# A Mamba and FFN kernel: some drives of the scan move from PSUM to the state's slot in SBUF, and the ring of states grows from 5 to 8

## The chip, the cores and the metric

One Trainium2 chip, eight cores. Each core does four of the 32 sequences on its own; the program is the same on all. The time is that of the slowest core, in microseconds on the device. Engines in the profile: PE is TensorE (PEld its weight loads), DVE VectorE, ACT ScalarE, POOL GpSimd, SP the queue that issues most DMAs.

## The reference

For x of 512 tokens by 256 channels, per sequence:

```
xn  = layernorm(x)
xn2 = layernorm(xn) * ln_g + ln_b
xi, z = split(xn2 @ W_in)                        # 512 channels each
u   = silu(conv4(xi) + conv_b)                   # causal, per channel
dt, B, C = split(u @ W_xp);  delta = softplus(dt @ W_dt + dt_bias)
h[t] = h[t-1] * exp(delta[t] * A) + (delta[t] * u[t]) * B[t]     # 512 channels x 16 states
y[t] = sum over states of h[t] * C[t]
out = x + xn + ((y + u * D_skip) * silu(z)) @ W_out + (silu(xn @ Wg.T) * (xn @ Wu.T)) @ Wd.T
```

The weights Wg, Wu and Wd are integers times 1/127. All is float32.

## The kernel before, in words

A core works through its four sequences, called rows 0 to 3. The recurrence is cut into 32 steps a row, 128 in all, numbered g: four tiles of 128 channels, and in each eight pairs of states. One step handles 128 channels, two states and 512 tokens, that is 128 x 1024 elements, and takes one operation or two on each engine:

- ScalarE makes the decay exp(delta * A) in two activations (`decays`, line 911).
- The drive (delta * u) * B is a product of 128 x 1024, made by VectorE (`drives`, line 1077) or by GpSimd (`pool_drive`, line 1200).
- VectorE runs the scan over both states (`scan`, line 1107) into a slot of the ring `h`.
- GpSimd multiplies the slot by C, in place (`weigh`, line 1187).
- TensorE adds the slot up into `yT` in PSUM by eight transposes (`add_step`, line 700) and counts `summed`. The first step of a tile waits until VectorE has taken the sum of the tile before (`YGATE`).

`STEP_KINDS` says for each step where its drive and decay lie. `p`: GpSimd makes the drive, straight into the slot of `h` in SBUF, and the decay lies in `decay_p` in PSUM, of which there is one. `d`: VectorE makes the drive into `drive` in PSUM, of which there is one, and the decay lies in one of four slots of `decay` in SBUF. `s`, which the table before doesn't use: VectorE makes the drive into the slot of `h`, and the decay lies in `decay_p`. So a drive into PSUM waits for the scan of the last step with its drive in PSUM, a decay in `decay_p` for the scan of the last step of kind `p` or `s`, and whatever is written into a slot of `h` for the `summed` of the step that had the slot before, five steps earlier.

`DRIVE_SPOTS` says where in its engine's queue a drive is issued: a whole number n means behind scan n (or behind weighing n on GpSimd), a half n.5 ahead of scan n + 1. These tables and the four plans `FIRST_PLAN` to `LAST_PLAN` fix the order of each engine's queue. A plan gives for each other stage (norms, projections, the FFN's `GATE`, `UP` and `DOWN`, the output `OUT`, the turns of y) the step behind which each engine does its part. `DOWN` 2 and 3 and `OUT` 1 and 3 add into the same bank of PSUM, the second half of the row's output. TensorE's products for these stages go through two banks, `general`, each waiting until ScalarE or VectorE has read the one before.

Where several stages follow one step on ScalarE, they stand in its queue ahead of the next step's decay: behind the decay of step 23 come the SILU of the FFN (`FFNSILU`, 128 x 3072) and `DUP` 3, the copy of du into PSUM, which waits until the drives of the tile before are made.

The last slot of `h` also holds the first x at the start, so slot `H_RING - 1` waits until x is stored.

Of the kernel before, what the change touches and what calls it, by code (L numbers as in the profile page):

```python
# [27 lines left out]
BC_SLOTS = 8  # L28
H_RING = 5
DECAY_RING = 4  # L30
# [70 lines left out]
    ("DOWN", 0): (27.2, None, None, None), ("DOWN", 1): (30.4, None, None, None),  # L101
    ("DOWN", 2): (33.1, None, None, None), ("DOWN", 3): (36.4, None, None, None),
    ("YGATE", 0): (None, None, 11.5, None), ("YGATE", 1): (None, None, 16.9, None),
    ("YGATE", 2): (None, None, 26.2, None), ("YGATE", 3): (None, None, 33, None),
    ("TURN", 0): (10.1, 13.9, None, None), ("TURN", 1): (17.2, 22.5, None, None),
    ("TURN", 2): (27.2, 31.4, None, None), ("TURN", 3): (32.5, 35, None, None), ("OUT", 0): (32.1, None, None, None),
    ("OUT", 1): (35.5, None, None, None), ("OUT", 2): (36, None, 37.8, None), ("OUT", 3): (36.5, None, 39.8, None),
    ("DUP", 0): (None, 0.5, None, None), ("DUP", 1): (None, 8.4, None, None), ("DUP", 2): (None, 14.8, None, None),
# [31 lines left out]
    ("DOWN", 1): (32.3, None, None, None), ("DOWN", 2): (36.2, None, None, None),  # L140
    ("DOWN", 3): (38.9, None, None, None), ("YGATE", 0): (None, None, 10.9, None),
    ("YGATE", 1): (None, None, 18.4, None), ("YGATE", 2): (None, None, 26.9, None),
    ("YGATE", 3): (None, None, 33, None), ("TURN", 0): (8.2, 12.2, None, None), ("TURN", 1): (17.3, 22.4, None, None),
    ("TURN", 2): (32.2, 36.2, None, None), ("TURN", 3): (34.2, 38.3, None, None),
    ("OUT", 0): (33.4, None, None, None), ("OUT", 1): (37.5, None, None, None), ("OUT", 2): (37.1, None, 39.6, None),
    ("OUT", 3): (39.2, None, 42, None), ("DUP", 0): (None, -0.1, None, None), ("DUP", 1): (None, 5.8, None, None),
# [31 lines left out]
    ("DOWN", 0): (21.8, None, None, None), ("DOWN", 1): (24.2, None, None, None),  # L178
    ("DOWN", 2): (26.4, None, None, None), ("DOWN", 3): (35.2, None, None, None),
    ("YGATE", 0): (None, None, 10.3, None), ("YGATE", 1): (None, None, 18.4, None),  # L180
    ("YGATE", 2): (None, None, 25.7, None), ("YGATE", 3): (None, None, 34, None),
    ("TURN", 0): (12.6, 18.2, None, None), ("TURN", 1): (19.7, 23.5, None, None),
    ("TURN", 2): (24.4, 26.2, None, None), ("TURN", 3): (53.9, 52.2, None, None),
    ("OUT", 0): (25.8, None, None, None), ("OUT", 1): (29.3, None, None, None), ("OUT", 2): (59, None, 34, None),
    ("OUT", 3): (65, None, 40.8, None), ("DUP", 0): (None, 0.3, None, None), ("DUP", 1): (None, 7, None, None),
# [25 lines left out]
def banks_of(pe_stages, plans):  # L211
# [30 lines left out]
STEP_KINDS = [  # L242
    ["ddddpddd", "ddpddddp", "pdpddpdd", "ddpdpdpd"],
    ["pddpddpd", "dpddpddp", "dpddpddd", "ddpdpdpd"],
    ["dpdddpdp", "dpddpdpd", "ppdpdddp", "pdddpdpd"],
    ["dpddpddd", "pddpdpdd", "dddppdpd", "ddpdpddd"],
]
DRIVE_SPOTS = [
# [4 lines left out]
]  # L253


def mamba_ffn_rows(nc, x, vectors, w_in, w_xp, w_dt, w_out, w_gate, w_up, w_down, ident, rows_out, out):
# [65 lines left out]
    with ctx:  # L322
# [48 lines left out]
        decay = sb("decay", [P, DECAY_RING, 2, L])  # L371
        h = sb("h", [P, H_RING, 2, L])
        direct = sb("direct", [P, 2, L])
# [5 lines left out]
        RES = token_major(XHT[:, :, :])  # L379
        X_first = token_major(h[:, H_RING - 1, :, :])  # L380
        Zlate = XN[:, :, :].rearrange("p a b -> p (a b)").rearrange("p (c f) -> p c f", c=2)
# [20 lines left out]
        eye_in, vectors_in = sem("eye_in"), sem("vectors_in")  # L402
# [146 lines left out]
        def _(pe):  # L549
            def open_bank(name, i, row):  # L550

                bank, n = fill_at[name, i, row]
                if n > 1:
                    pe.wait_ge(drained[bank], n - 1)
                return general[bank], filled[bank]
# [17 lines left out]
            def stage(name, i, row):  # L573
                if name in ("LN", "LN2"):

                    bank, done = open_bank(name, i, row)
                    for t in range(TT):
# [104 lines left out]
            def add_step(b, s):  # L682
# [13 lines left out]
                for j in range(2):  # L696
                    if end and j:
                        pe.wait_ge(last_weighted, 1)
                    for t in range(TT):
                        last = pe.matmul(yT[:, t * P:(t + 1) * P], h[:, (STEPS * b + s) % H_RING, j, t * P:(t + 1) * P], eye[:, :],  # L700
                                         is_transpose=True, start=(pair == 0 and j == 0 and t == 0),
# [3 lines left out]
            for f in pe_stages.get(-1, []):  # L705
                if f == ("LN2", 0, 0):
                    pe.wait_ge(eye_in, 16)
                stage(*f)
# [231 lines left out]
        def _(dve):  # L940
# [110 lines left out]
            def drives(b, s):  # L1051
# [14 lines left out]
                if in_sbuf[g]:  # L1066
                    if g >= H_RING:
                        dve.wait_ge(summed, g - H_RING + 1)
                    elif g == H_RING - 1:
                        dve.wait_ge(spilled, 16)  # L1070
# [201 lines left out]
```

## Time and profile before

| | us |
|---|---|
| three runs | 500.74, 500.95, 502.37; median 500.95 |
| the profiled execution | 502.75 |
| its span on the slowest core, core 1 | 500.9 |
| spans of the eight cores | 494.6 to 500.9 |
| VectorE busy, core 1 | 464.3 |
| GpSimd busy | 422.9 |
| TensorE busy | 420.8 |
| ScalarE busy | 363.2 |

The span runs from the first to the last instruction of a core; the execution's own time is 1.85 us longer than the longest of them. Busy shares are means over stages that differ, and TensorE's clock isn't the same on all cores, so the list of cores belongs beside the page.

### The profile page before, as it was taken

How to read it: one execution, taken by the hardware profiler on the slowest of the kernel's cores; microseconds unless marked ns; L12 is line 12 of the kernel's file. 1: busy time of each engine (PE TensorE's matmuls, PEld its weight loads, DVE VectorE, ACT ScalarE, POOL GpSimd, SP SyncE). 2: the span in 40 equal slices, each digit the busy share in tenths (PEclk: the TensorE clock that was granted, in tenths of full speed). 3: DMA queues.
4: the chain of work that ended last, by engine and by line, in shares of the span. 5: the costliest groups of instructions: out<-in, count | busy, mean ns of one | idle time of the engine just before them, and what ended most of it. 6: DMA issues, size and time to landing. Idle time of an engine off the chain costs nothing. (4 is left out here: it accounts for less than half of the span.)

```text
span 500.9 us, 6316 instructions; the slowest of 8 cores (494.6 to 500.9 us)
## 1 busy us (share of the span) xinstructions
PE 420.8 (84%) x2184; PEld 299.5 (60%) x2184; DVE 464.3 (93%) x368; ACT 363.2 (73%) x542; POOL 422.9 (84%) x197
## 2 busy tenths in 40 slices
PE   7978958897989897798888979798887897978886
PEld 6335746575547874484457856557455785545774
DVE  4777999999989999999999999999999999999994
ACT  3689999598988487598949668768889733676330
POOL 2007998589899899969799999999999999999981
PEclk9999998899989898999999999989999988999999
DMA  7668301001498200101176400100388301000001
GB/s 188 201 169 307 135 0 42 1 2 43 101 271 282 103 21 1 43 2 42 21 272 266 177 22 22 43 1 0 64 262 283 127 22 54 10 1 1 1 0 42
DMA packets 16799, 45.63 MB, mean 91 GB/s; under 512 B 1264, under 2 KB 11376, under 8 KB 12928
## 3 DMA queue, kind: packets, MB, share of 16 engines
q1 hardware_dynamic: 16480, 44.98, 28.2%
q8 instruction: 17, 0.28, 0.2%
q10 hardware_dynamic: 288, 0.26, 0.2%
q14 instruction: 14, 0.11, 0.1%
HBM read 39.99 MB, written 5.24 MB: 90 GB/s over the span
## 5 line engine op out<-in xcount | busy, mean ns | idle before, releaser
L1187 POOL TENSOR_TENSOR h<-h,BC 128x1024 f32<-128x1024 f32 x128 | 299.8, 2365 | 52.7 <-ACT BC L835 31.3
L1107 DVE TENSOR_TENSOR_SCAN h<-decay,drive 128x1024 f32<-128x1024 f32 x83 | 188.8, 2275 | 1.2
L700 PE MATMUL y_du<-eye,h 128*128 128x128 f32 x1024 | 135.9, 281 | 20.8 <-POOL h L1187 12.0
L700 PEld LDWEIGHTS y_du<-eye,h 128*128 128x128 f32 x1024 | 120.6, 145 | 51.9 <-issue 25.2
L911 ACT ACTIVATE decay<-DELTA,negA 128x511 f32<-128x511 f32 x170 | 111.8, 711 | 1.7 <-DVE h L1107 1.6
L1077 DVE TENSOR_TENSOR drive<-y_du,BC 128x1024 f32<-128x1024 f32 x83 | 102.1, 1230 | 10.0 <-DMA BC<-rows_out 2.5
L1107 DVE TENSOR_TENSOR_SCAN h<-decay_p,h 128x1024 f32<-128x1024 f32 x43 | 98.0, 2279 | 0.4 <-ACT decay_p L911 0.3
L911 ACT ACTIVATE decay_p<-DELTA,negA 128x511 f32<-128x511 f32 x86 | 55.7, 681 | 23.4 <-DVE h L1107 22.7
L1200 POOL TENSOR_TENSOR h<-YGT,BC 128x1024 f32<-128x1024 f32 x23 | 54.6, 2374 | 7.7 <-PE y_du L700 7.7
L728 ACT ACT_TABLE_LOAD x46 | 59.0, 1283 | 2.5 <-PEq L1268 1.7
L561 PE MATMUL general<-XNT,W_u 128*128 128x512 f32 x96 | 47.4, 622 | 8.0 <-DVE HG L1010 4.9
L561 PE MATMUL general<-XNT,W_g 128*128 128x512 f32 x96 | 47.4, 624 | 5.5 <-DVE XHT L1049 3.1
L568 PE MATMUL general<-W_d,HG 128*128 128x256 f32 x192 | 45.3, 388 | 3.8 <-DVE HG L1010 2.6
L1200 POOL TENSOR_TENSOR h<-XC,BC 128x1024 f32<-128x1024 f32 x20 | 47.5, 2373 | 0.0
L568 PEld LDWEIGHTS general<-W_d,HG 128*128 128x128 f32 x192 | 36.3, 195 | 9.7 <-issue 3.6
L588 PE MATMUL general<-XHT,W_in 128*128 128x512 f32 x56 | 30.6, 690 | 6.8 <-DVE CPRE L994 4.3
L994 DVE SCALAR_TENSOR_TENSOR CPRE<-general,vecs,CPRE 128x511 f32<-128x511 f32 (+2 forms) x42 | 30.8, 744 | 5.9 <-ACT CPRE L785 4.9
L599 PE MATMUL general<-W_in,XHT 128*128 128x128 f32 x256 | 32.0, 280 | 2.9 <-DVE CPRE L994 2.1
L561 PEld LDWEIGHTS general<-XNT,W_u 128*128 128x128 f32 x96 | 17.1, 195 | 27.1 <-issue 13.5
L599 PEld LDWEIGHTS general<-W_in,XHT 128*128 128x128 f32 x256 | 30.1, 193 | 4.7 <-issue 4.5
L568 PE MATMUL general<-W_out,YGT 128*128 128x256 f32 x128 | 30.0, 381 | 0.3 <-ACT YGT L888 0.3
L561 PEld LDWEIGHTS general<-XNT,W_g 128*128 128x128 f32 x96 | 17.4, 197 | 21.3 <-issue 14.0
(101 smaller groups left out, 408.2 us busy)
## 6 DMA issues: line engine op xcount, KB each, us to landing
BC<-rows_out SPq DMA_DIRECT2D x30, 1024.0 KB, 6.4
XHT<-out SPq DMA_DIRECT2D x4, 512.0 KB, 3.8
out<-XHT SPq DMA_DIRECT2D x8, 256.0 KB, 2.2
CPRE<-x SPq DMA_DIRECT2D x3, 512.0 KB, 7.4
out<-CPRE SPq DMA_DIRECT2D x3, 512.0 KB, 3.0
W_in<-w_in SPq DMA_DIRECT2D x2, 512.0 KB, 9.6
rows_out<-xp_rows SPq DMA_DIRECT2D x8, 128.0 KB, 3.6
HG<-w_gate SPq DMA_DIRECT2D x1, 768.0 KB, 9.5
```

What stands on the lines that cost most here:

```text
L561: last = pe.matmul(bank[0:w.shape[-1], :], w, moving(c), start=(c == 0), stop=(c == tiles - 1))
L568: last = pe.matmul(bank[:, t * D:(t + 1) * D], moving(c)[:, (2 * half + t) * P:(2 * half + t + 1) * P], weight(c), start=(start and c == t ...
L588: last = pe.matmul(bank[:, :], W_in[:, c, i * P:(i + 1) * P], XHT[:, c, :], start=(c == 0), stop=(c == KD - 1))
L599: last = pe.matmul(bank[:, t * P:(t + 1) * P], XHT[:, c, t * P:(t + 1) * P], W_in[:, c, DI + i * P:DI + (i + 1) * P], start=(c == 0), stop ...
L700: last = pe.matmul(yT[:, t * P:(t + 1) * P], h[:, (STEPS * b + s) % H_RING, j, t * P:(t + 1) * P], eye[:, :], is_transpose=True, start=(pa ...
L728: act.preload_act_table_set(needed)
L911: last = nc.scalar.activation(place[:, j, 1:L], DELTA[:, tile, 1:L], ACT.Exp, scale=negA[:, tile, n:n + 1])
L994: nc.vector.scalar_tensor_tensor(out=CPRE[:, i, j:L], in0=bank[:, 0:L - j], scalar=taps[:, i, K - 1 - j:K - j], in1=CPRE[:, i, j:L], op0=A ...
L1077: nc.vector.tensor_tensor(made, du_from.to_broadcast([P, 2, L]), b_from, ALU.mult).then_inc(drive_made, 1)
L1107: nc.vector.tensor_tensor_scan(h[:, g % H_RING, :, :].rearrange("p a b -> p (a b)"), decayed.rearrange("p a b -> p (a b)"), driven.rearran ...
L1187: nc.gpsimd.tensor_tensor(hs, hs, BC[:, n, 2:2 + hs.shape[1], :], ALU.mult).then_inc(weighted, 1)
L1200: nc.gpsimd.tensor_tensor(h[:, g % H_RING, :, :], du(tile).to_broadcast([P, 2, L]), BC[:, n, 0:2, :], ALU.mult).then_inc(pool_drive_made, 1)
```

## The change

Three things change. The ring `h` has 8 slots in place of 5. In the tables twelve steps of kind `d` become `s` (the short description of the change says fifteen; the tables have twelve: steps 6, 12, 23, 25, 34, 67, 102, 106, 111, 113, 120 and 126), with new places for drives around them. And in the plans of rows 1 to 3 the stages `DOWN` 3 and `OUT` 1 trade places on TensorE. The wait for the identity matrix moves into the stage that uses it first.

```diff
...
-H_RING = 5
+H_RING = 8
...
-    ("DOWN", 2): (33.1, None, None, None), ("DOWN", 3): (36.4, None, None, None),
+    ("DOWN", 2): (33.1, None, None, None), ("DOWN", 3): (35.5, None, None, None),
-    ("OUT", 1): (35.5, None, None, None), ("OUT", 2): (36, None, 37.8, None), ("OUT", 3): (36.5, None, 39.8, None),
+    ("OUT", 1): (36.4, None, None, None), ("OUT", 2): (36, None, 37.8, None), ("OUT", 3): (36.5, None, 39.8, None),
...
-    ("DOWN", 3): (38.9, None, None, None), ("YGATE", 0): (None, None, 10.9, None),
+    ("DOWN", 3): (37.5, None, None, None), ("YGATE", 0): (None, None, 10.9, None),
-    ("OUT", 0): (33.4, None, None, None), ("OUT", 1): (37.5, None, None, None), ("OUT", 2): (37.1, None, 39.6, None),
+    ("OUT", 0): (33.4, None, None, None), ("OUT", 1): (38.9, None, None, None), ("OUT", 2): (37.1, None, 39.6, None),
...
-    ("DOWN", 2): (26.4, None, None, None), ("DOWN", 3): (35.2, None, None, None),
+    ("DOWN", 2): (26.4, None, None, None), ("DOWN", 3): (29.3, None, None, None),
-    ("OUT", 0): (25.8, None, None, None), ("OUT", 1): (29.3, None, None, None), ("OUT", 2): (59, None, 34, None),
+    ("OUT", 0): (25.8, None, None, None), ("OUT", 1): (35.2, None, None, None), ("OUT", 2): (59, None, 34, None),
...
 STEP_KINDS = [
-    ["ddddpddd", "ddpddddp", "pdpddpdd", "ddpdpdpd"],
-    ["pddpddpd", "dpddpddp", "dpddpddd", "ddpdpdpd"],
-    ["dpdddpdp", "dpddpdpd", "ppdpdddp", "pdddpdpd"],
-    ["dpddpddd", "pddpdpdd", "dddppdpd", "ddpdpddd"],
+    ["ddddpdsd", "ddpdsddp", "pdpddpds", "dspdpdpd"],
+    ["pdspddpd", "dpddpddp", "dpddpddd", "ddpdpdpd"],
+    ["dpdsdpdp", "dpddpdpd", "ppdpdddp", "pdddpdpd"],
+    ["dpddpdsd", "pdspdpds", "dsdppdpd", "sdpdpdsd"],
 DRIVE_SPOTS = [
-    [[-1, 0, 1, 2, 1, 3.5, 5, 6], [7, 8, 7, 9.5, 11, 12, 13, 12], [13, 15.5, 15, 17.5, 19, 18, 20.5, 22], [23, 24, 23, 25.5, 25, 27.5, 27, 29.5]],
-    [[-3, -0.5, 1, 0, 2.5, 4, 3, 5.5], [7, 6, 8.5, 10, 9, 11.5, 13, 12], [14.5, 14, 16.5, 18, 17, 19.5, 21, 22], [23, 24, 23, 25.5, 25, 27.5, 27, 29.5]],
-    [[-1, -2, 0.5, 2, 3, 2, 4.5, 4], [6.5, 6, 8.5, 10, 9, 11.5, 11, 13.5], [13, 14, 16.5, 16, 18.5, 20, 21, 20], [21, 23.5, 25, 26, 25, 27.5, 27, 29.5]],
-    [[-1, -2, 0.5, 2, 1, 3.5, 5, 6], [5, 7.5, 9, 8, 10.5, 10, 12.5, 14], [15, 16, 17, 16, 17, 19.5, 19, 21.5], [23, 24, 23, 25.5, 25, 27.5, 29, 30]],
+    [[-1, 0, 1, 2, 1, 4, 5, 6], [7, 8, 7, 10, 10.5, 12, 13, 12], [13, 15.5, 15, 17.5, 19, 18, 21, 21.5], [23, 23.5, 23, 25.5, 25, 27.5, 27, 29.5]],
+    [[-3, 0, 0.5, 0, 2.5, 4, 3, 5.5], [7, 6, 8.5, 10, 9, 11.5, 13, 12], [14.5, 14, 16.5, 18, 17, 19.5, 21, 22], [23, 24, 23, 25.5, 25, 27.5, 27, 29.5]],
+    [[-1, -2, 1, 2, 3, 2, 4.5, 4], [6.5, 6, 8.5, 10, 9, 11.5, 11, 13.5], [13, 14, 16.5, 16, 18.5, 20, 21, 20], [21, 23.5, 25, 26, 25, 27.5, 27, 29.5]],
+    [[-1, -2, 0.5, 2, 1, 4, 4.5, 6], [5, 8, 8.5, 8, 10.5, 10, 13, 13.5], [15, 15.5, 17, 16, 17, 19.5, 19, 22], [23, 24, 23, 25.5, 25, 28, 28.5, 30]],
...
             def stage(name, i, row):
                 if name in ("LN", "LN2"):
+                    if name == "LN2" and row == 0:
+                        pe.wait_ge(eye_in, 16)
                     bank, done = open_bank(name, i, row)
...
             for f in pe_stages.get(-1, []):
-                if f == ("LN2", 0, 0):
-                    pe.wait_ge(eye_in, 16)
```

## Rows read from the trace of the kernel before

**Rows 1.** The page: busy time of each engine of core 1.
```profile
PE 420.8 (84%) x2184; PEld 299.5 (60%) x2184; DVE 464.3 (93%) x368; ACT 363.2 (73%) x542; POOL 422.9 (84%) x197
```

**Rows 2.** Waits of VectorE, core 1: us in total, times, longest.
```profile
DVE drive L1077 <- DMA BC<-rows_out: 2.5, 1, 2.5
DVE HG L1010 <- PE general L561: 2.0, 1, 2.0
```

**Rows 3.** The cores: span and mean granted clock of TensorE.
```profile
core 1: 500.9 us, clock 0.963
...
core 6: 500.8 us, clock 0.844
```

**Rows 4.** Timeline of VectorE, core 1: start us, us, line, operation.
```profile
66.45 1.23 DVE L1077 TENSOR_TENSOR drive<-y_du,BC 128x1024 f32<-128x1024 f32 x1
67.71 2.29 DVE L1107 TENSOR_TENSOR_SCAN h<-decay,drive 128x1024 f32<-128x1024 f32 x1
70.11 1.23 DVE L1077 TENSOR_TENSOR drive<-y_du,BC 128x1024 f32<-128x1024 f32 x1
71.25 2.28 DVE L1107 TENSOR_TENSOR_SCAN h<-decay_p,h 128x1024 f32<-128x1024 f32 x1
73.44 0.67 DVE L1042 TENSOR_TENSOR YGT<-y_du,Z 128x512 f32<-128x512 f32 x1
```

**Rows 5.** Groups by line and form: busy us, mean ns, idle before.
```profile
L1107 DVE TENSOR_TENSOR_SCAN h<-decay,drive 128x1024 f32<-128x1024 f32 x83 | 188.8, 2275 | 1.2
...
L911 ACT ACTIVATE decay<-DELTA,negA 128x511 f32<-128x511 f32 x170 | 111.8, 711 | 1.7 <-DVE h L1107 1.6
L1077 DVE TENSOR_TENSOR drive<-y_du,BC 128x1024 f32<-128x1024 f32 x83 | 102.1, 1230 | 10.0 <-DMA BC<-rows_out 2.5 <-DVE h L1107 0.5 <-ACT y_du L861 0.3
L1107 DVE TENSOR_TENSOR_SCAN h<-decay_p,h 128x1024 f32<-128x1024 f32 x43 | 98.0, 2279 | 0.4 <-ACT decay_p L911 0.3
...
L911 ACT ACTIVATE decay_p<-DELTA,negA 128x511 f32<-128x511 f32 x86 | 55.7, 681 | 23.4 <-DVE h L1107 22.7 <-DVE decay_p L1082 0.5
```

**Rows 6.** Core 1, stretches: length, busy PE, PEld, DVE, ACT, POOL, clock, DMA.
```profile
100.00:150.00 50.00, 42.91 (x221) 28.08 (x220) 46.91 (x35) 46.81 (x59) 45.68 (x21) 0.97 0.37 103
253.30:344.10 90.80, 77.22 (x436) 57.70 (x435) 88.82 (x69) 66.41 (x110) 90.05 (x41) 0.98 0.27 100
```

**Rows 7.** Timelines of ScalarE and VectorE, core 1, steps 20 to 27.
```profile
114.69 1.32 ACT L911 ACTIVATE decay<-DELTA,negA 128x511 f32<-128x511 f32 x2
...
121.77 0.60 ACT L861 ACTIVATE y_du<-YGT 128x512 f32<-128x512 f32 x1 [1.68 <-DVE drive L1077]
...
135.28 1.33 ACT L911 ACTIVATE decay<-DELTA,negA 128x511 f32<-128x511 f32 x2
...
112.36 2.29 DVE L1107 TENSOR_TENSOR_SCAN h<-decay,drive 128x1024 f32<-128x1024 f32 x1
...
137.15 2.28 DVE L1107 TENSOR_TENSOR_SCAN h<-decay,drive 128x1024 f32<-128x1024 f32 x1
```

**Rows 8.** Timeline of VectorE, core 6: scans 13 and 111, `UP` 4.
```profile
79.29 2.29 DVE L1107 TENSOR_TENSOR_SCAN h<-decay,drive 128x1024 f32<-128x1024 f32 x1 [0.69 <-ACT decay L911]
...
432.56 2.29 DVE L1107 TENSOR_TENSOR_SCAN h<-decay,drive 128x1024 f32<-128x1024 f32 x1 [0.94 <-PE y_du L700]
...
456.26 0.66 DVE L1010 TENSOR_TENSOR HG<-general,HG 128x512 f32<-128x512 f32 x1
```

**Rows 9.** Waits of GpSimd, core 1.
```profile
POOL h L1200 <- PE y_du L700: 7.7, 3, 6.0
```

**Rows 10.** The same stretch of core 6, then core 1; TensorE, core 6.
```profile
419.00:461.00 42.00, 40.88 (x164) 25.98 (x164) 40.47 (x29) 27.05 (x39) 40.19 (x20) 0.78 0.06 19
...
419.00:461.00 42.00, 34.89 (x164) 21.92 (x164) 41.37 (x29) 27.08 (x41) 41.81 (x19) 0.96 0.06 19
...
452.96 4.38 PE L561 MATMUL general<-XNT,W_u 128*128 128x512 f32 x8
```

**Rows 11.** Waits of ScalarE, core 1.
```profile
ACT decay_p L911 <- DVE h L1107: 22.7, 10, 4.2
```

## The prediction

> **What bounds the kernel now.** The page comes first. VectorE is busy for 464.3 of 500.9 us, GpSimd for 422.9, ScalarE for 363.2 [rows 1]. The list of VectorE's waits then says where the other 36.6 us are: after 50 us the longest ahead of the tail is 2.0 us [rows 2]. So from 50 to 491 us the kernel is VectorE's queue, and what isn't busy there is small gaps between its own instructions. Two of the cores decide the end, on different dies: core 1 (500.9 us, clock 0.963) and core 6 (500.8 us, clock 0.844) [rows 3]; I follow both.
>
> The timeline of VectorE shows the gaps [rows 4]. The scan at 71.25 is followed 2.19 us later by an independent operation. The scan at 67.71 is followed 2.40 us later by the drive that overwrites the one PSUM buffer `drive` which this scan read. So a drive that has to wait for the scan just ahead costs 0.21 us more. The drive at 66.45 is followed by its own scan 1.26 us later, the drive at 70.11 by another step's scan 1.14 us later: 0.12 us more when the scan needs the drive just issued.
>
> **What the change does to these gaps.** Twelve letters of the tables go from `d` to `s`. An `s` drive writes h's slot, so it no longer waits for the last PSUM scan, and nine of the twelve are issued ahead of the scan in front of their own; the drives before them move by half a step. Written out from the tables with VectorE's stages in between, the queue has 63 drives right behind the scan that they wait for, and 35 scans right behind their own drive. After the change it has 34 and 26. That is 29 x 0.21 = 6.1 us and 9 x 0.12 = 1.1 us, 7.2 us in all. By places: steps 3 to 31 have 10 and 2 of them (2.3 us), steps 31 to 35 2 and 1 (0.54), steps 64 to 68 3 and 0 (0.63), steps 99 to 127 14 and 6 (3.7).
>
> The operations themselves keep their price. The scan takes 2275 ns with the decay in SBUF and the drive in PSUM, and 2279 ns the other way about; the decay activations take 711 ns into SBUF and 681 into PSUM [rows 5]. A drive into SBUF isn't in the trace. The nearest row is the 1230 ns into PSUM, and the most that a change of memory makes in these rows is ScalarE's 30 ns. I take 1230, as the scan hardly changes, and keep 30 ns either way: 0.4 us over twelve, up or down.
>
> **What the collar on ScalarE costs.** A step of kind `s` has its decay in `decay_p`, of which there is one, so ScalarE may write it only once the scan of the SBUF step before is over; before, it ran up to four PSUM steps ahead. ScalarE's queue is in order, so everything behind that decay waits too. I went through each of the twelve places with the rows of both engines.
>
> Steps 20 to 30 are the bad place. ScalarE is busy for 46.8 of 50 us there [rows 6]. Step 23's decay started at 114.69 [rows 7]. Now it has to wait for scan 21, which follows scan 20 (112.36) directly and is over 2.19 + 2.28 us after it: start 116.9. Behind it are a table load, the SILU of the FFN and the copy of du, which at present waits 1.68 us for drive 23. All this starts 2.2 us later, less 0.1 that the decay into PSUM is shorter, so the wait is used up and the chain is 0.43 us late from the copy (121.77) on. It stays busy as far as the third softplus. Scan 27 at 137.15 had 0.54 us to spare on its decay (135.28 + 1.33), so it gains 0.1 at most. Then TensorE waits for that softplus to free the bank of the last `UP`, and VectorE already waits 2.0 us for that product [rows 2]. So these steps don't give their 1.1 us but lose 0.4.
>
> Steps 3 to 19: on core 6 scan 13 waits 0.69 us for ScalarE's decay [rows 8]. ScalarE there is busy from the start on, and VectorE has no say in when it arrives. I take 0 for core 6: what VectorE gains ahead of scan 13 is waited away, and what it may lose by taking scan 4 ahead of drive 5 (at most 1.1 us, the drive's place in the queue) mostly too. On core 1 that swap fills a wait of 2.5 us for the load of BC [rows 2]; some 0.8 us stay there.
>
> Steps 31 to 35: scan 34, one result stage, drive 36 and then scan 35. Decay 35 (two activations, under 1.4 us with the wake-up) fits under these 1.7 us of VectorE (0.6 and 1.14), with 0.2 to spare: 0.54 gained.
>
> Steps 64 to 68: GpSimd is busy for 90.05 of the 90.8 us from 253.3 [rows 6], and scan 78, near 319 us, follows its drive at once. What VectorE gains here it gives back there. With a ring of 8 the drive at 253.33 needn't wait 0.41 us for the sums [rows 9], so 0.1 is left.
>
> Steps 99 to 127: on core 6 TensorE is busy for 40.88 of the 42 us from 419, at a granted clock of 0.78, where core 1 has 34.89 at 0.96 [rows 10]. Step 111's decay now waits for scan 109, so the copies of the gates behind it come 1 us later, and TensorE, which needs their banks, can't deliver the `UP` products sooner than now. `UP` 4 is through half of 4.38 us after 452.96, at 455.15, and VectorE takes it at 456.26 [rows 8, 10]: 1.1 us of room, of which I leave 0.8 after the later gates. So of 3.7 us core 6 keeps 0.7 up to step 104, 0.8 to step 118, and 0.9 after it: 2.4. The ring of 8 removes its wait of 0.94 us for the sums at step 111 [rows 8], but that falls into the same room. On core 1 GpSimd is full in that stretch (41.81 of 42), and I leave it 0.5 of the 3.7: 3.2.
>
> The ring of 8 costs 12 KB of SBUF a partition and nothing in time; the waits it eases on GpSimd (7.7 us in three, one of 6.0) [rows 9] lie beside VectorE's work. The exchange of `DOWN` 3 and `OUT` 1 puts as many matmuls of one shape in either place, 0. The wait on the identity is one more instruction at the start, under work that waits for x: 0.
>
> **The sum** for core 6: 0 - 0.4 + 0.54 + 0.1 + 2.4 = 2.64 us, say 2.7. For core 1: 0.8 - 0.4 + 0.54 + 0.1 + 3.2 = 4.2. The slower core then has 498.1 us of span. The profiled execution took 502.75 us for its 500.9; the runs without a profile have a median of 500.95, so I take the gain off that: **498.2 us**.
>
> **A rule that speaks against it.** That independent neighbours follow each other 0.12 to 0.21 us sooner is read from [rows 4]. The Trainium skill ("VectorE: DVE Perf Modes", The DRAIN you can't avoid) says that the next operation doesn't start until the pipe is empty, and that a semaphore after each costs nothing more. By it the first term would be 0 and not 7.2 us. The trace doesn't agree: 2.40 against 2.19 us for scans of one shape.
>
> **The rivals.**
> 1. The gaps close and nothing gives it back: 500.95 - 7.2 = 493.8. For it: VectorE is the bound on every core. Against it: 0.54 us of room at scan 27 and a full TensorE on one die. Chance 0.14, for 493 to 495.8.
> 2. All is swallowed: ScalarE's chain in row 0 and TensorE on the die with the low clock take what is left, 499.5 to 502.4. It decides if `UP` 4 and 5 come 0.8 us later than I have them, and scan 35 loses its 0.1 us of slack. Chance 0.17. The same time comes out if the gaps are drawn out by the pipe and not by the wait, so that the rows' difference moves to other neighbours; that is the mechanism of the rule above, and I give it 0.03 of its own, as the rows contradict it.
> 3. Slower, by the collar alone: ScalarE's present waits for a scan ahead of `decay_p` are 22.7 us in 10, 2.3 each, the longest 4.2 [rows 11]. Between 100 and 150 us three decays get such a wait newly or nearer (23, 25 and 26), against 3.2 us of idle time there [rows 6]. At 2.3 each ScalarE is 3.7 us late, at 4.2 it is 9.4 late, where I have 0.4. Less the 3.0 us gained elsewhere that is 501.6 or 507.3. It decides once each wait is over 2.6 us. Chance 0.12, for 502.5 to 507.3.
> 4. The forecast, 495.8 to 499.4: chance 0.54.
>
> **How the numbers follow.** 0.3% is 1.5 us, about what a measurement of this kernel tells from no change. Faster is rival 1 and the forecast: 0.68; within 0.3% 0.20; slower 0.12. The range takes in the forecast, most of rival 2 and the upper part of rival 1: 495.0 to 501.5. The drive's 0.4 us either way lies inside it. Gains alone, the forecast's own range is 495.8 to 499.4.
>
> **What the profile of the changed kernel would show.** VectorE's busy time stays at 464 within 1 us, and the span falls. Scan to next drive is 2.19 us at the changed places (right), or 2.40 (the rule is right). Step 23's decay starts behind scan 21, and VectorE waits for ScalarE at scan 27, and over 2 us for `UP` 5. GpSimd's waits for TensorE (7.7 us) are gone. In 420 to 460 us the cores of the die with the low clock show TensorE full and VectorE waiting for `HG`'s products, which core 1 doesn't. I am wrong if scan 27 starts as early as VectorE's queue allows, if core 6 keeps all 3.7 us of the last row, or if scans 26, 35 or 107 wait for `decay_p` by more than 0.3 us.

## The result, and the profile after

The changed kernel takes 497.67 us (median of four runs, 497.37 to 498.07), the kernel before beside it 501.66 us (four runs, 500.74 to 502.49). The ratio is 0.9906, with a 95% interval of 0.9883 to 0.9929: faster, by 4.7 us of 501.66 by this ratio, and by 4.0 us between the two medians. The forecast was 498.2 us, a gain of 2.7 us on the median of 500.95 that the kernel before had in three runs; with the fourth run it is 501.66. So 0.7 us of the nearness of 498.2 to 497.67 is luck: the gain itself was forecast 1.3 to 2.0 us too small.

The profiled execution took 497.53 us. Page and cores of it, to be held against [rows 1, 3]; the page is of core 2, the slowest:

```profile
PE 453.2 (91%) x2184; PEld 325.8 (66%) x2184; DVE 461.1 (93%) x368; ACT 363.1 (73%) x542; POOL 422.9 (85%) x197
```

```profile
core 1: 494.8 us, clock 0.920
core 2: 495.6 us, clock 0.873
...
core 6: 495.3 us, clock 0.920
```

The span of the slowest core fell from 500.9 to 495.6. GpSimd and ScalarE are busy as long as before. VectorE's busy time fell by 3.2 us, though the number of its instructions is the same and each takes what it took, to within 0.02 us. The timeline below explains this: two neighbours that needn't wait for each other overlap by 0.08 to 0.09 us (a scan of 2.27 us is followed after 2.18), and overlapping time counts once.

The timeline of VectorE on core 1 from scan 20 on (start, duration) shows the new order at steps 21 to 23. It answers to the lines of [rows 4, 7]:

```profile
109.49 1.23 DVE L1077 TENSOR_TENSOR drive<-y_du,BC 128x1024 f32<-128x1024 f32 x1
110.76 2.29 DVE L1107 TENSOR_TENSOR_SCAN h<-decay,drive 128x1024 f32<-128x1024 f32 x1
112.96 2.27 DVE L1107 TENSOR_TENSOR_SCAN h<-decay_p,h 128x1024 f32<-128x1024 f32 x1
115.14 1.21 DVE L1077 TENSOR_TENSOR drive<-y_du,BC 128x1024 f32<-128x1024 f32 x1
116.26 1.22 DVE L1077 TENSOR_TENSOR h<-y_du,BC 128x1024 f32<-128x1024 f32 x1
117.39 2.28 DVE L1107 TENSOR_TENSOR_SCAN h<-decay,drive 128x1024 f32<-128x1024 f32 x1
119.58 2.27 DVE L1107 TENSOR_TENSOR_SCAN h<-decay_p,h 128x1024 f32<-128x1024 f32 x1
...
135.20 0.69 DVE L1010 TENSOR_TENSOR HG<-general,HG 128x512 f32<-128x512 f32 x1 [1.41 <-PE general L561]
135.81 2.28 DVE L1107 TENSOR_TENSOR_SCAN h<-decay,drive 128x1024 f32<-128x1024 f32 x1
```

Drive 22 starts 2.18 us after scan 21, where a drive that has to wait for its scan starts 2.40 us after it. The drive of step 23, written to `h`, starts 1.12 us after drive 22, and scan 22 starts 1.13 us after that. The last two lines are the product `UP` 2 and scan 27: the wait of 1.41 us is in front of the product, and scan 27 itself waits for nothing.

VectorE's groups by form on core 1, beside [rows 5]:

```profile
L1107 DVE TENSOR_TENSOR_SCAN h<-decay,drive 128x1024 f32<-128x1024 f32 x71 | 161.6, 2276 | 1.6 <-DVE drive L1077 0.8
L1107 DVE TENSOR_TENSOR_SCAN h<-decay_p,h 128x1024 f32<-128x1024 f32 x55 | 125.3, 2277 | 4.2 <-ACT decay_p L911 2.2 <-POOL h L1200 1.9
L1077 DVE TENSOR_TENSOR drive<-y_du,BC 128x1024 f32<-128x1024 f32 x71 | 86.9, 1223 | 3.9 <-ACT y_du L861 0.3
...
L1077 DVE TENSOR_TENSOR h<-y_du,BC 128x1024 f32<-128x1024 f32 x12 | 14.5, 1212 | 0.0
```

The scans take 2276 and 2277 ns as before. A drive into SBUF takes 1212 ns, 18 less than the 1230 I had taken: 0.2 us over twelve. The idle time ahead of the PSUM drives fell from 10.0 to 3.9 us. GpSimd's waits for TensorE ahead of its drives [rows 9] are gone from core 1's list, and ScalarE waits longer for scans ahead of `decay_p` [rows 11]:

```profile
ACT decay_p L911 <- DVE h L1107: 37.2, 20, 5.0
```

Where the time came from is read best from the starts of the scans. Each number below is the time from one scan's start to another's, the mean over the eight cores of one profiled execution; "before" and "changed" are the two kernels, and the columns behind them are experiments told below.

```
scans      before  changed  ring 8  all but  last row  row 0   old     five
                            only    ring 8   only      back    places  more
3 to 20     67.84    67.61   68.59    67.79    68.18    67.76   68.53   67.87
20 to 31    38.55    38.78   38.48    39.15    38.50    38.43   40.82   38.69
31 to 36    15.51    14.89   15.51    14.95    15.51    14.89   15.26   16.01
36 to 64   104.00   103.98  103.98   103.98   103.99   103.98  103.97  111.87
64 to 71    26.02    25.32   25.33    25.42    25.33    25.39   25.31   25.31
71 to 78    22.04    22.69   22.59    22.34    22.24    22.27   22.65   22.17
78 to 99    75.87    75.82   75.82    75.74    75.79    75.89   75.74   80.15
99 to 127   93.76    90.07   93.51    93.58    90.15    89.97   92.87   89.65
3 to 127   443.58   439.15  443.81   442.94   439.68   438.59  445.14  451.71
```

The gain is 4.43 us on the mean core, and 3.69 of it lie between scans 99 and 127. Scans 3 to 20 can't be read closely: they took 66.8 to 69.9 us on single cores, in all these kernels alike. For small differences in the whole the timed ratios count.

TensorE's clock has to be read beside these means. From scan 99 to 127 the kernel before took 93.50 to 93.67 us on six cores, whether their mean granted clock there was 0.95 to 0.96 or 0.85, and 94.4 to 94.5 on cores 6 and 5 (0.85). The changed kernel took 89.66 us on the cores with 0.96 to 0.98, 90.31 on those with 0.94 and 90.64 on those with 0.81. So the gain is 3.8 us at the high clock and 2.9 at the low one, or 3.8 against a core like 6.

### The profile page after: what moved, and what is told of

It is laid out like the page before. It is cut to its first block, busy times and chain, and to the rows that moved or that the text cites. A ratio compares the mean times of both kernels' runs of the same rounds, so it can differ in the third digit from the quotient of the medians.

```text
span 495.6 us, 6317 instructions; the slowest of 8 cores (492.7 to 495.6 us)
## 1 busy us (share of the span) xinstructions
PE 453.2 (91%) x2184; PEld 325.8 (66%) x2184; DVE 461.1 (93%) x368; ACT 363.1 (73%) x542; POOL 422.9 (85%) x197
## 4 chain that ended last, share of the span: by engine, by line
PE 31%; DVE 22%; POOL 13%; ACT 11%; issue 11%; DVEq 0%; POOLq 0%; ACTq 0%
DVE h L1107 15%; PE y_du L702 10%; PE general L568 9%; POOL h L1187 8%; PE general L561 6%; POOL h L1200 4%; DVE drive L1077 3%; ACT L728 3%; DVE CPRE L994 3%; ACT decay_p L911 3%; PE general L601 2%; PE general L590 2%; ACT decay L911 2%; PE general L614 1%; POOL YGT L1176 1%
## 5 line engine op out<-in xcount | busy, mean ns | idle before, releaser
L1107 DVE TENSOR_TENSOR_SCAN h<-decay,drive 128x1024 f32<-128x1024 f32 x71 | 161.6, 2276 | 1.2 <-DVE drive L1077 0.4
L702 PEld LDWEIGHTS y_du<-eye,h 128*128 128x128 f32 x1024 | 131.7, 153 | 39.7 <-issue 29.6
L702 PE MATMUL y_du<-eye,h 128*128 128x128 f32 x1024 | 146.1, 297 | 7.9 <-DVE YGT L1042 5.2
L1107 DVE TENSOR_TENSOR_SCAN h<-decay_p,h 128x1024 f32<-128x1024 f32 x55 | 125.2, 2277 | 3.9 <-POOL h L1200 2.8
L911 ACT ACTIVATE decay<-DELTA,negA 128x511 f32<-128x511 f32 x146 | 96.3, 711 | 1.3 <-DVE h L1107 1.2
L911 ACT ACTIVATE decay_p<-DELTA,negA 128x511 f32<-128x511 f32 x110 | 71.3, 681 | 33.4 <-DVE h L1107 33.2
L1077 DVE TENSOR_TENSOR drive<-y_du,BC 128x1024 f32<-128x1024 f32 x71 | 86.8, 1223 | 3.9 <-ACT y_du L861 0.3
L561 PE MATMUL general<-XNT,W_u 128*128 128x512 f32 x96 | 52.9, 689 | 0.6 <-ACT DELTA L846 0.6
L568 PE MATMUL general<-W_d,HG 128*128 128x256 f32 x192 | 51.1, 424 | 1.9 <-DVE HG L1010 1.4
L568 PE MATMUL general<-W_out,YGT 128*128 128x256 f32 x128 | 34.3, 423 | 0.2 <-ACT YGT L888 0.2
```

Of the source, the lines that this page charges most:

```text
L561: last = pe.matmul(bank[0:w.shape[-1], :], w, moving(c), start=(c == 0), stop=(c == tiles - 1))
L568: last = pe.matmul(bank[:, t * D:(t + 1) * D], moving(c)[:, (2 * half + t) * P:(2 * half + t + 1) * P], weight(c), start=(start and c == t ...
L911: last = nc.scalar.activation(place[:, j, 1:L], DELTA[:, tile, 1:L], ACT.Exp, scale=negA[:, tile, n:n + 1])
L1077: nc.vector.tensor_tensor(made, du_from.to_broadcast([P, 2, L]), b_from, ALU.mult).then_inc(drive_made, 1)
L1107: nc.vector.tensor_tensor_scan(h[:, g % H_RING, :, :].rearrange("p a b -> p (a b)"), decayed.rearrange("p a b -> p (a b)"), driven.rearran ...
```

## The experiments

**The ring alone.**

The kernel before, with

```diff
-H_RING = 5
+H_RING = 8
```

> The kernel before with a ring of 8 states and nothing else changed. The gaps theory (as predicted: the gain is VectorE's shorter gaps, and the ring is free and useless) expects at most 0.1 us: 0.999 to 1.001 of before, scans 71, 78 and 111 starting as far from scan 3 as before. The ring theory (GpSimd's wait of 0.41 to 1.19 us for the sums at its drive near 253 us is what makes scan 71 late, and its wait of 1.06 us near 444 us makes scan 111 late on cores 5 and 6) expects GpSimd's waits for TensorE ahead of its drives to vanish, VectorE's wait of 0.6 us ahead of scan 71 to vanish, and that of 0.94 to 1.03 us ahead of scan 111 too: 0.7 us earlier at scan 78 on most cores, 1.5 to 1.7 us in all on cores 5 and 6, a ratio near 0.998.

Measured: 0.9997 of before (0.9981 to 1.0013). The waits went as the ring theory says, the time as the gaps theory says. The stretch from scan 64 to 71 got 0.69 us shorter on the mean core. This depends on TensorE's clock: at 0.81 it took 26.2 us with the ring of 5 (six cores before) and 25.4 with the ring of 8 (cores 4 and 5 here), at 1.00 it took 25.4 and 25.3. The 1 us ahead of scan 111 on cores 5 and 6 is gone too (scans 99 to 127 in 93.5 us there, 94.5 and 94.4 before), but that isn't shown to be the ring's: only cores at 0.81 waited there before, and here every core had 0.96 or more from scan 111 on. From scan 71 to 78 the mean core lost 0.55 us again, and what is left, some 0.4 us, is below what the timed runs tell. How GpSimd holds scan 71 is seen on core 6 of the kernel before, in the timelines of GpSimd, ScalarE and VectorE:

```profile
290.71 1.66 POOL L1158 TENSOR_TENSOR rstd<-norm_in,power 128x8 f32<-128x8 f32 x1
...
292.40 0.21 ACT L745 ACTIVATE neg_rstd<-rstd 128x8 f32<-128x8 f32 x1 [2.67 <-POOL rstd L1158]
...
293.45 1.28 ACT L911 ACTIVATE decay_p<-DELTA,negA 128x511 f32<-128x511 f32 x2
...
294.82 2.29 DVE L1107 TENSOR_TENSOR_SCAN h<-decay_p,h 128x1024 f32<-128x1024 f32 x1 [0.60 <-ACT decay_p L911]
```

The inverse deviation waits for its turn in GpSimd's queue, ScalarE waits for it, and decay 71 stands behind that. With the ring of 8 GpSimd's drive near 250 us no longer waits for the sums, its whole queue is earlier, and so is scan 71.

**All but the ring.**

The changed kernel, with

```diff
-H_RING = 8
+H_RING = 5
```

> The changed kernel with the ring of 5 put back. The gaps theory expects all of the gain to stay: 0.990 to 0.992 of before, and 0 to 0.1 us from the changed kernel. The ring theory expects the stretch from scan 64 to scan 78 to gain nothing (the changed kernel keeps up to 0.9 us there on core 2), GpSimd to wait for the sums near 253 us again, and at scan 111 some of the 3.7 us of the last row to be waited away: 1 to 2 us slower than the changed kernel. By the rule that a neighbour's independence saves nothing, the gain would be the ring's and fall away wholly here: ratio 1.000.

Measured: 0.9991 of before (0.9971 to 1.0012). Nearly all of the gain is gone. That is the number which the rule against independence gives, but not for its reason: the other stretches are within 0.4 us of the changed kernel (64 to 71, too, as all eight cores had the clock of 1.00 there), and the last row is back at 93.58 us by one single wait. VectorE's timeline on core 2:

```profile
420.80 2.26 DVE L1107 TENSOR_TENSOR_SCAN h<-decay_p,h 128x1024 f32<-128x1024 f32 x1
422.98 1.21 DVE L1077 TENSOR_TENSOR drive<-y_du,BC 128x1024 f32<-128x1024 f32 x1
427.93 1.23 DVE L1077 TENSOR_TENSOR h<-y_du,BC 128x1024 f32<-128x1024 f32 x1 [3.74 <-PE y_du L702]
429.07 2.28 DVE L1107 TENSOR_TENSOR_SCAN h<-decay,drive 128x1024 f32<-128x1024 f32 x1
```

The third line is the drive of step 111. It is issued ahead of scan 110 and writes a slot of `h`. In a ring of 5 that slot still holds state 106, and the sums that read it are not done. The timelines of GpSimd and TensorE show why they are late: the first of these two weighings, that of state 106, is over near 422.4, but twelve gate products stand ahead of the sums in TensorE's queue.

```profile
420.07 4.70 POOL L1187 TENSOR_TENSOR h<-h,BC 128x1024 f32<-128x1024 f32 x2
```

```profile
420.59 3.60 PE L561 MATMUL general<-XNT,W_g 128*128 128x512 f32 x8
424.96 1.98 PE L561 MATMUL general<-XNT,W_g 128*128 128x512 f32 x4 [0.77 <-ACT HG L721]
426.78 1.04 PE L702 MATMUL y_du<-eye,h 128*128 128x128 f32 x8
```

A drive into PSUM had no such condition; its scan had it, a drive and a scan later. So the ring is not an extra of this change. It is what lets an SBUF drive be issued early.

**The ring of 5, without step 111.**

The changed kernel; the strings and numbers are those of steps 104 to 111.

```diff
-H_RING = 8
+H_RING = 5
-"pdspdpds"
+"pdspdpdd"
-[5, 8, 8.5, 8, 10.5, 10, 13, 13.5]
+[5, 8, 8.5, 8, 10.5, 10, 12.5, 14]
```

> The changed kernel with the ring of 5, and with step 111 alone a PSUM drive again at its old place (drive 110 too). With a ring of 5 and all twelve, drive 111, issued ahead of scan 110, waited 3.74 us for the sums of step 106, which had the same slot. If that one wait is all that the ring is worth, this kernel has lost only it: 0.991 to 0.993 of before, scan 105 to scan 113 in 24.5 to 25.8 us against 28.1 to 28.5. If the ring of 8 does more than that for VectorE (scan 71, GpSimd's drives), it stays over 0.995.

Measured: 0.9945 (0.9927 to 0.9963), between the two. Scans 105 to 113 took 26.4 us on the mean core, 0.6 over the upper end. On core 2 the next SBUF drive, that of step 113, waits in its place:

```profile
432.98 1.22 DVE L1077 TENSOR_TENSOR h<-y_du,BC 128x1024 f32<-128x1024 f32 x1 [1.32 <-PE y_du L702]
```

So it isn't one unlucky wait: with step 111 back, the next SBUF drive meets the same limit. The other four of the row (102, 106, 120 and 126) wait for nothing with a ring of 5.

**A ring of 6.**

The changed kernel, with

```diff
-H_RING = 8
+H_RING = 6
```

> The changed kernel with a ring of 6. The slot of step 111 is then last used by step 105 where drive 111 is made, one step of sums earlier than with 5; GpSimd takes 2.3 us a step, and 2.3 more for a drive of its own in between, so drive 111 should wait 3.74 - 2.3 = 1.4 us or nothing. One wait theory: 0.991 to 0.994, 0 to 1.5 us slower than the changed kernel. If all eight states are needed, it is near 0.997.

Measured: 0.9915 (0.9894 to 0.9935), within the intervals level with the change. Scans 99 to 127 took 89.66 us. One more slot carries the gain; the last two do nothing here.

**The last row alone.**

The changed kernel with the first three rows of both tables as before. The kinds of them:

```diff
-    ["ddddpdsd", "ddpdsddp", "pdpddpds", "dspdpdpd"],
-    ["pdspddpd", "dpddpddp", "dpddpddd", "ddpdpdpd"],
-    ["dpdsdpdp", "dpddpdpd", "ppdpdddp", "pdddpdpd"],
+    ["ddddpddd", "ddpddddp", "pdpddpdd", "ddpdpdpd"],
+    ["pddpddpd", "dpddpddp", "dpddpddd", "ddpdpdpd"],
+    ["dpdddpdp", "dpddpdpd", "ppdpdddp", "pdddpdpd"],
```

> The changed kernel with kinds and places of the first three rows (steps 0 to 95) put back, so only the seven steps 99 to 127 that became SBUF drives, the ring of 8 and the exchange of the two products stay. The gaps theory expects scan 99 to scan 127 to shrink by 3.7 us on cores whose TensorE has the high clock there and by 2.9 on those with the low one, and the whole to be 2.5 to 3.7 us faster than before (0.9925 to 0.995). The rival that the early rows carry the gain (through the first 12 steps or the ring) expects under 1.5 us here (over 0.997).

Measured: 0.9929 (0.9907 to 0.9951). Scans 99 to 127 took 90.15 us on the mean core, as in the changed kernel. They took 89.66 on the four cores of one die (clock 0.96 to 1.00) and 90.64 on the other (0.81). This is three quarters of the gain, with six of the twelve steps (102, 106, 111, 113, 120 and 126; the expectation counts one too many). The stretch 64 to 71 gets its 0.7 us here too, without the SBUF drive 67: where TensorE's clock was low before, it is the ring's.

**Steps 20 to 31, and all of row 0, as before.**

The changed kernel, steps 16 to 31, with

```diff
-"pdpddpds", "dspdpdpd"
+"pdpddpdd", "ddpdpdpd"
-[13, 15.5, 15, 17.5, 19, 18, 21, 21.5], [23, 23.5, 23, 25.5,
+[13, 15.5, 15, 17.5, 19, 18, 20.5, 22], [23, 24, 23, 25.5,
```

and then with steps 0 to 15 as before, too:

```diff
-"ddddpdsd", "ddpdsddp"
+"ddddpddd", "ddpddddp"
-[[-1, 0, 1, 2, 1, 4, 5, 6], [7, 8, 7, 10, 10.5, 12, 13, 12],
+[[-1, 0, 1, 2, 1, 3.5, 5, 6], [7, 8, 7, 9.5, 11, 12, 13, 12],
```

> The changed kernel with steps 22 to 25 of row 0 as before (23 and 25 are PSUM drives again, at their old places). My predicted collar on ScalarE (decay 23 waits for scan 21 and makes everything behind it late, a loss of 0.4 us where 1.1 were to be had) expects scan 20 to scan 31 to take 38.4 us as before, against 38.8 in the changed kernel: 0.35 us faster than the changed kernel, VectorE's wait of 1.4 us ahead of the product at scan 27 down to 0.1. The TensorE theory (its queue is full at the low clock from scan 20 to scan 27, so nothing is gained or lost there whatever ScalarE does) expects scan 20 to scan 27 to stay within 0.1 us of 25.0 either way, and the whole within 0.3 us of the changed kernel.

> The changed kernel with all of row 0 (steps 0 to 31: SBUF drives 6, 12, 23 and 25, and scan 4 ahead of drive 5) as before. By my prediction these steps give 0 on core 6, 0.8 on core 1 up to step 20 and -0.4 after it; by the stretches of the runs so far, scan 20 to scan 31 took 38.55 us on the mean core before and 38.77 after. So this kernel should be level with the changed one: 0.989 to 0.992 of before. If the 10 drives and 2 scans of row 0 count with their 2.3 us, it is 0.995.

Measured: 0.9906 (0.9876 to 0.9936) with steps 22 to 25 back, and 0.9906 (0.9891 to 0.9921) with all of row 0 back. Both are level with the change. On the four cores of the second die the first one took 38.43 us from scan 20 to 31, where every core of the changed kernel took 38.77 or 38.78: the collar costs 0.35 us. (The first die had another clock here and lies between 38.0 and 39.6.) But scans 20 to 27 took 24.96 us there, 25.05 in the changed kernel and 24.95 on the six cores before that had the same clock of 0.81. So at this clock nothing was to be had up to scan 27, as the rival of the full TensorE says. The stretch of the changed kernel that answers to the first line of [rows 6], core 1:

```profile
100.00:150.00 50.00, 49.08 (x222) 33.58 (x221) 47.54 (x34) 46.05 (x58) 43.42 (x20) 0.81 0.38 123
```

TensorE, at a granted clock of 0.81, is busy for 49.08 of 50 us (core 1 before, in [rows 6], had 0.97 here). But the gain also vanishes where TensorE isn't full. On core 2 of the run with all but the ring the clock was 1.00, TensorE was busy for 20.04 of the 24.68 us from scan 20 to 27, and VectorE still waited for `UP` 2, whose products waited for the softplus on ScalarE (VectorE's and TensorE's timelines):

```profile
132.97 0.69 DVE L1010 TENSOR_TENSOR HG<-general,HG 128x512 f32<-128x512 f32 x1 [0.99 <-PE general L561]
...
130.95 1.98 PE L561 MATMUL general<-XNT,W_u 128*128 128x512 f32 x4 [0.41 <-ACT DELTA L846]
```

At that clock cores with the old kinds and places took 24.8 us, so 0.1 was to be had, and it is ScalarE's queue, which the prediction named, that takes the gain. Row 0's four SBUF drives could be left out of the change.

**Drive 5 ahead of scan 4 again.**

The changed kernel, with

```diff
-[[-1, 0, 1, 2, 1, 4, 5, 6],
+[[-1, 0, 1, 2, 1, 3.5, 5, 6],
```

> The changed kernel with drive 5 ahead of scan 4 again. Scan 3 to scan 7 took 14.95 to 17.09 us on the eight cores before and 15.7 to 16.7 after, so the swap should be worth nothing on the mean core: 0.989 to 0.992. If the swap is what fills the wait for BC and carries the slowest core, this is 1 us slower than the changed kernel (0.993).

Measured: 0.9918 (0.9904 to 0.9933), level with the change within the intervals. The 0.6 us between the two ratios could be there or not; this run doesn't tell.

**The exchange of `DOWN` 3 and `OUT` 1 alone.**

The kernel before, and in the other two plans alike:

```diff
-("DOWN", 3): (36.4, None, None, None),
+("DOWN", 3): (35.5, None, None, None),
-("OUT", 1): (35.5, None, None, None),
+("OUT", 1): (36.4, None, None, None),
```

> The kernel before with only the exchange of the products DOWN 3 and OUT 1 in the plans of rows 2 to 4 of the program. My prediction: 0, so 0.999 to 1.001. If the exchange makes GpSimd's du of the last row or the gates early or late, a stretch from scan 90 on changes by over 0.2 us.

Measured: 1.0000 (0.9990 to 1.0011). No stretch moved by over 0.2 us.

**The kinds without the places.**

The changed kernel with all four rows of `DRIVE_SPOTS` as before; of the first row:

```diff
-[[-1, 0, 1, 2, 1, 4, 5, 6], [7, 8, 7, 10, 10.5, 12, 13, 12], [13, 15.5, 15, 17.5, 19, 18, 21, 21.5], [23, 23.5, 23,
+[[-1, 0, 1, 2, 1, 3.5, 5, 6], [7, 8, 7, 9.5, 11, 12, 13, 12], [13, 15.5, 15, 17.5, 19, 18, 20.5, 22], [23, 24, 23,
```

> The changed kernel with every drive at its place of before: the twelve are written to SBUF, but nine of them stay behind the scan ahead of their own. Of the 29 drives that no longer stand behind the scan they wait for, 21 are left, and of the 9 scans that no longer stand behind their own drive, none. In scans 99 to 127 it is 11 and 0: 93.5 us of before should become 93.5 - 11 x 0.21 = 91.2, where the changed kernel has 89.7 to 90.6; the whole 0.993 to 0.996. If what matters is only that a drive lies in SBUF, this equals the changed kernel (0.991); if only the order matters, it equals before (1.000).

Measured: 1.0052 (1.0029 to 1.0074), slower than before, which no theory had. On core 3 the last row took 91.08 us, near the 91.2 expected. On cores 0 and 1, at a clock of 0.80, it took 95.0, and from scan 20 to 31 the mean core lost 2.3 us. The timelines of VectorE and ScalarE on core 0:

```profile
126.44 2.29 DVE L1107 TENSOR_TENSOR_SCAN h<-decay,drive 128x1024 f32<-128x1024 f32 x1 [1.47 <-ACT decay L911]
```

```profile
117.85 1.30 ACT L911 ACTIVATE decay_p<-DELTA,negA 128x511 f32<-128x511 f32 x2 [1.83 <-DVE h L1107]
119.16 1.28 ACT L728 ACT_TABLE_LOAD   x1
120.46 2.77 ACT L882 ACTIVATE HG<-HG 128x3072 f32<-128x3072 f32 x1
123.13 0.58 ACT L861 ACTIVATE y_du<-YGT 128x512 f32<-128x512 f32 x1
123.73 1.28 ACT L728 ACT_TABLE_LOAD   x1
125.02 1.33 ACT L911 ACTIVATE decay<-DELTA,negA 128x511 f32<-128x511 f32 x2
```

Decay 23 waits 1.83 us for scan 21, and decay 24, the fifth instruction behind it, comes 1.47 us late for scan 24. In the changed kernel (core 1) decay 23 waits less:

```profile
115.26 1.30 ACT L911 ACTIVATE decay_p<-DELTA,negA 128x511 f32<-128x511 f32 x2 [0.48 <-DVE h L1107]
```

There scan 21 stands ahead of drive 22, and so frees `decay_p` a drive's length earlier. That is the second use of the moves by half a step, and I had counted the gaps alone. In the last row core 0 waits 1.44 us for the sums and later 1.53 us for `FFNSILU` on ScalarE; which decay started that chain wasn't followed.

**Five SBUF drives more.**

The changed kernel; the lines are the kinds of steps 32 to 95 and, of the places, those of steps 32 to 47:

```diff
-    ["pdspddpd", "dpddpddp", "dpddpddd", "ddpdpdpd"],
-    ["dpdsdpdp", "dpddpdpd", "ppdpdddp", "pdddpdpd"],
+    ["pdspdspd", "dpdspddp", "dpddpdsd", "ddpdpdpd"],
+    ["dpdsdpdp", "dpddpdpd", "ppdpdsdp", "pdsdpdpd"],
-    [[-3, 0, 0.5, 0, 2.5, 4, 3, 5.5], [7, 6, 8.5, 10, 9, 11.5, 13, 12],
+    [[-3, 0, 0.5, 0, 2.5, 3.5, 3, 5.5], [7, 6, 9, 9.5, 9, 11.5, 13, 12],
```

> The changed kernel with five more SBUF drives, at steps 37, 43, 54, 85 and 90, with drives 42, 53, 84 and 89 moved half a step as in the change. The gaps theory counts 11 fewer drives behind the scan they wait for and 3 fewer scans behind their own drive: 11 x 0.21 + 3 x 0.12 = 2.7 us, of which 1.7 us (7 and 2, scans 36 to 55) lie where no engine but VectorE is full: the stretch from scan 36 to 64 should fall from 104.0 to 102.3 us, the whole to 0.985 to 0.988 of before. The collar theory (the decay of a step that needs the one decay_p right after has to wait) expects scans 38, 44 or 92 to wait for decay_p and the kernel to come out level with the changed one or slower.

Measured: 1.0195 (1.0169 to 1.0220). The kernel is slower, as the collar theory allowed, and by more than it asked for: scans 36 to 64 took 111.87 us in place of 103.98. Two timelines of core 2, VectorE and ScalarE, around steps 40 to 43:

```profile
178.57 1.23 DVE L1077 TENSOR_TENSOR drive<-y_du,BC 128x1024 f32<-128x1024 f32 x1 [1.85 <-ACT y_du L861]
184.90 2.29 DVE L1107 TENSOR_TENSOR_SCAN h<-decay_p,h 128x1024 f32<-128x1024 f32 x1 [2.31 <-POOL h L1200]
```

```profile
187.22 1.30 ACT L911 ACTIVATE decay_p<-DELTA,negA 128x511 f32<-128x511 f32 x2 [3.77 <-DVE h L1107]
188.46 0.57 ACT L721 ACTIVATE HG<-general 128x512 f32<-128x512 f32 x1
188.94 0.71 ACT L871 ACTIVATE direct<-XC,vecs 128x512 f32<-128x512 f32 x1
193.84 1.30 ACT L911 ACTIVATE decay_p<-DELTA,negA 128x511 f32<-128x511 f32 x2 [4.19 <-DVE h L1107]
```

Drive 40 waits for its copy of du from ScalarE, and scan 41 for GpSimd's drive. Then ScalarE stands still for 3.77 and 4.19 us ahead of decays 43 and 44, and the copies of the gates behind them start that much later. The scans that wait aren't the ones expected (38, 44 or 92): on core 2 scan 46 waits 2.87 us for its decay in SBUF, scan 47 0.40 us and scan 87 3.90 us for `decay_p`. Only a part of VectorE's waits (5.2 us in three) names `decay_p`; that the others come from what is queued behind it is read from the order of the queues, and wasn't shown wait by wait. None of the three stretches with these steps (31 to 36, 36 to 64, 78 to 99) got shorter. How each single step would do wasn't tried.

## Why the prediction held, and where it didn't

**The gaps: right.** Neighbours that don't depend on each other follow some 0.2 us sooner behind a scan and 0.12 behind a drive, wherever the change made them so. Steps 31 to 36, with nothing else around, gave 0.62 us for the 0.54 counted, and the last row 3.84 at the high clock for the 3.7 counted. The Trainium skill ("VectorE: DVE Perf Modes", The DRAIN you can't avoid) says that "the semaphore costs nothing extra here", and taken alone that would have this term at 0. The trace doesn't agree for these scans and drives: 2.18 us from scan to drive without the dependence, 2.36 to 2.42 with it. The same section also says that "A next op that is not held starts earlier", which the prediction left out; with that sentence the trace agrees, as 2.18 us is less than the scan's own 2.27.

**Steps 20 to 31: right in size, one place off.** -0.4 foreseen, -0.23 on the mean core and -0.34 on six of eight. Decay 23 starts behind scan 21, as said. But VectorE's wait is ahead of `UP` 2, not at scan 27, and only 0.47 us are left ahead of `UP` 5. On core 1, at clock 0.81, the softplus that frees the bank of `UP` 2 ended at 132.71 us and TensorE came out of its own full queue at 132.89; at 1.00 the softplus alone was the limit. So the chain over ScalarE was right in kind, and at the low clock TensorE stands beside it as a second limit, which the prediction had not named for these steps.

**Steps 64 to 78: nothing is left, as foreseen, but by another way.** I wrote that the ring would give back a wait of 0.41 us near 253 us. That was core 1's, at a clock of 1.00; on core 2, at 0.81, the same drive waited longer.

```profile
251.32 2.37 POOL L1200 TENSOR_TENSOR h<-YGT,BC 128x1024 f32<-128x1024 f32 x1 [1.19 <-PE y_du L700]
```

(GpSimd's timeline of the kernel before, core 2.) Up to scan 71 the mean core gained 0.70 us by the ring (0.8 to 0.9 on the six cores that had the low clock before, 0.1 on cores 0 and 1). Then four cores lost 0.9 to 1.1 us ahead of scan 75, where TensorE came late with the sums. TensorE's timeline and a stretch of it on core 6 of the changed kernel, and the same stretch on core 2, which lost nothing:

```profile
297.12 3.78 PE L561 MATMUL general<-XNT,W_g 128*128 128x512 f32 x4 [3.11 <-DVE XHT L1049]
...
302.40 2.12 PE L561 MATMUL general<-XNT,W_g 128*128 128x512 f32 x4
```

```profile
297.00:302.00 5.00, 4.88 (x11) 2.71 (x12) 4.90 (x4) 3.86 (x7) 5.00 (x3) 0.50 0.15 52
...
297.00:302.00 5.00, 4.66 (x23) 2.77 (x22) 4.90 (x4) 3.41 (x7) 5.00 (x3) 1.00 0.15 52
```

**Steps 99 to 127: the step that failed.** "TensorE, which needs their banks, can't deliver the `UP` products sooner than now", and so core 6 would keep 2.4 of 3.7 us. It kept 4.75, in an execution in which it had the high clock in this row; that alone would prove little. But cores 2 and 3 had the low one, 0.81. Core 2, the stretch that answers to [rows 10], and `UP` 4 on TensorE and VectorE:

```profile
414.00:456.00 42.00, 40.38 (x166) 25.00 (x165) 41.22 (x29) 27.36 (x39) 41.38 (x20) 0.81 0.06 19
```

```profile
449.93 4.38 PE L561 MATMUL general<-XNT,W_u 128*128 128x512 f32 x8
...
452.24 0.69 DVE L1010 TENSOR_TENSOR HG<-general,HG 128x512 f32<-128x512 f32 x1 [0.21 <-PE general L561]
```

TensorE is as full as on core 6 before (40.38 against 40.88 of 42 us), and still VectorE waits only 0.21 us for `UP` 4, and 0.57 for the sums near 416. From the start of scan 99 to the end of `UP` 4's products it is 62.4 us on core 6 before (455.15 less 392.75) and 60.8 on core 2 after (452.12 less 391.32): TensorE came 1.6 us earlier, at the low clock. The stretch from 419 us on hid where the room was. Over the whole way from scan 99, core 6 before and core 2 after:

```profile
392.75:455.15 62.40, 55.39 (x255) 38.73 (x254) 60.25 (x39) 33.14 (x50) 59.24 (x28) 0.87 0.05 17
...
391.33:452.12 60.79, 59.17 (x260) 41.80 (x259) 60.10 (x39) 34.78 (x51) 59.96 (x28) 0.81 0.05 18
```

Before, TensorE was idle for 7.0 us of it, and 6.6 of these, in three waits, it stood for GpSimd's weighings, which follow VectorE's scans; after, it was idle for 1.6. And even where it was busy for 97% it had a wait for VectorE. On core 6 before, `UP` 3 stood for a bank that VectorE had to free:

```profile
449.70 2.39 PE L561 MATMUL general<-XNT,W_u 128*128 128x512 f32 x4 [0.39 <-DVE HG L1010]
```

Cores 2 and 3 gained 3.0 and 2.9 us from scan 99 to 127, cores 0, 1 and 7 3.8. I had 2.4 for the low clock and 3.2 for the high one: 0.5 to 0.6 us too little either way. For core 6 itself the term was further off. Its 94.41 us at 0.85 against 90.64 at 0.81 is a gain of 3.8 at the low clock, 1.4 more than the 2.4: the wait of 0.94 us at step 111 is gone as well, which I had let fall into the same room.

**The ring: right alone, wrong as part of the change.** "Ring 8: 0 in time" is what the ring alone measures. What I missed is that an early SBUF drive inherits the wait for the slot, so that without the ring 3.7 us are lost at step 111. It changed no number of the forecast, as the change has the ring.

**VectorE's busy time** was to stay within 1 us of 464 and is 461.1. Each of the 38 pairs that became independent overlaps by 0.08 us: 3.0 us. That this time would count once was missed.

The sum: 2.7 us on core 6 and 4.2 on core 1 were foreseen, 4.74 and 5.08 from scan 3 to 127 measured, in single executions in which the clocks differ, and 4.77 for the slowest core (445.02 to 440.25). Of the rivals, the full gain of 7.2 us is excluded by steps 3 to 31, which had 2.3 of it and gave nothing. The collar as a loss of the whole did not happen, but it is real: it is 0.35 us at steps 20 to 31, and with five drives more the stretch from scan 3 to 127 is 12.6 us longer than in the changed kernel.

## What to carry to other kernels

A queue without visible waits can still hold time in its neighbours, here about one per cent of the kernel: count the pairs where an instruction needs the one right ahead of it, and see what an independent pair takes. Where a result is given a new place, list what the new place makes it wait for (here a slot of the ring in use and the one decay buffer), and what stands behind each of those waits in an in-order queue; that, and not the pair count, decides at which steps it pays. A full engine downstream didn't bound the gain here, because ahead of the full stretch it still waited for work that the faster engine brings forward; so look at it from the first changed instruction on. And the faster VectorE feels TensorE's clock: the last row took 93.5 us at either clock before, but for the wait on cores 5 and 6, and takes 1.0 us longer at the low one now.

## What the runs showed of the hardware that was not expected

Neighbours on VectorE that don't depend on each other overlap in the records: a scan of 2.27 us, and the next instruction 2.18 us after its start. Dependent ones leave 0.10 to 0.13 us behind a scan and 0.03 behind a drive. In this kernel every such dependence is also a wait for a semaphore that the neighbour counts up, so these runs don't tell the price of the data from that of the wait.

A drive with all operands in SBUF took 1212 ns, one into PSUM 1223 ns in the same kernel.

In the changed kernel TensorE's granted clock on core 6 was 0.50 (1.2 of 2.4 GHz) from 297 to 302 us, behind an idle time of 3.11 us that ended at 297.12; before that idle time it was 1.00. Four gate products took 3.78 us there and 2.12 a little later. Core 2 had an idle time of 3.13 us at the same place and stayed at 1.00. What decides between them these runs don't show.
